# Four message-passing layers on one core: the node updates of layers two to four regroup their sums

### Which function is being tuned?

```python
# layers two to four, a = node_vec1, agg = segment sum of messages
sc_s = s @ sc_ws * a * _inv(S_IN);  sc_v = einsum('nci,cd->ndi', v, sc_wv) * a * _inv(V_IN)
o_s, o_v = (agg through lin2) * a
# second:  update = cos(angle) * sc + sin(angle) * conv,  angle from agg and a
# third:   update = sc + alpha * conv, conv a mean over the edges
# fourth:  pre = sc + o
scalars = silu(pre_s[:, :64]);  gates = sigmoid(pre_s[:, 64:96])
update = concatenate([scalars, (gates[:, :, None] * pre_v).reshape(n, 96)], -1)
x = _layernorm(x + update)      # mean and variance over the 160 values
```

### Which lines change?

In the second and third stages VectorE itself forms scaled aggregate plus row, in four `scalar_tensor_tensor` operations, one for each row group, and then product times coefficient plus that, in four more; ScalarE's scaled copies and GpSimd's sum go away. In the fourth stage TensorE adds the aggregate in PSUM through two products with the identity, ScalarE takes the sigmoid from PSUM with the attribute as scale, in four operations, and VectorE multiplies product, attribute and gate in eight; `R3`, VectorE's sum and GpSimd's multiply go away.

```diff
-                def times_attr(tr): ...
-                def plus_row(tr): ...
-                def scaled_aggregate(tr): ...
-                def before_gates(tr): ...
...
                 def gates(tr):
-                    ac.wait_ge(S["gate_in"], cnt(ph, "gate_in", tr))
-                    ac.activation(SGN[tr.b][:, :, :], R3[tr.b][:, :, 96:192], ACT.Sigmoid).then_inc(S["sig_done"], 1)
+                    b, q = tr.b, tr.m
+                    ac.wait_ge(S4["nldx"][q], node_dma(l, tr, PERX))
+                    ac.wait_ge(S["ob_full"], cnt(ph, "ob_full", tr))
                     for j in range(T):
+                        o = 192 * (j % 2)
+                        last = ac.activation(SGN[b][:, j, :], NPO[b][:, j // 2, o + 96:o + 192], ACT.Sigmoid,
+                                             scale=X[q][:, j, ATTR:ATTR + 1])
+                    last.then_inc(S["sig_done"], 1)
...
+                    if l == 3:
+                        pe.wait_ge(S4["nlda"][tr.m], node_dma(l, tr, PERA))
+                        for k in range(2):
+                            dst = NPO[b][:, k, 0:2 * w].rearrange("p (t f) -> p t f", t=2)
+                            pe.matmul(dst, ident[:, :], AG[tr.m][:, 2 * k:2 * k + 2, 0:w], start=True, stop=True)
                     for j in range(T):
                         o = w * (j % 2)
                         pe.matmul(NPO[b][:, j // 2, o + 32:o + w], NT[b][:, j * NP:(j + 1) * NP], nwm[l][:, :],
-                                  start=True, stop=True)
+                                  start=l < 3, stop=True, skip_group_check=l == 3)
...
                 def update(tr):
+                    if l in (1, 2):
+
+                        ve.wait_ge(S4["nlda"][q], node_dma(l, tr, PERA))
+                        ve.wait_ge(S["co_done"], cnt(ph, "co_done", tr))
+                        for j in range(T):
+                            ins = ve.scalar_tensor_tensor(T2B[b][:, j, :], AG[q][:, j, 0:F], co[b][:, T + j:T + j + 1],
+                                                          x[:, j, 0:F], op0=ALU.mult, op1=ALU.add)
+                        ins.then_inc(S["t2_done"], 1)
+                        ve.wait_ge(S["t2_done"], cnt(ph, "t2_done", tr))
...
-                        ve.tensor_tensor(by_bank(r, 0, F), ob(b, 0, F), k4, ALU.mult).then_inc(S["ob_used"], 1)
+                        for j in range(T):
+                            ins = ve.scalar_tensor_tensor(r[:, j, 0:F], NPO[b][:, j // 2, F * (j % 2):F * (j % 2) + F],
+                                                          k[:, j:j + 1], T2B[b][:, j, :], op0=ALU.mult, op1=ALU.add)
+                        ins.then_inc(S["ob_used"], 1)
                         ve.wait_ge(S["ob_used"], cnt(ph, "ob_used", tr))
-                        ve.wait_ge(S["t2_done"], cnt(ph, "t2_done", tr))
-                        c.step(ve.tensor_tensor(r[:, :, 0:F], r[:, :, 0:F], T2B[b][:, :, :], ALU.add))
...
-                        ve.tensor_tensor(r3[:, :, 96:F], r3[:, :, 96:F], SGN[b][:, :, 0:CS], ALU.mult)
+                        for j in range(T):
+                            ve.scalar_tensor_tensor(r[:, j, 0:CS], NPO[b][:, j // 2, 192 * (j % 2) + 96:192 * (j % 2) + F],
+                                                    x[:, j, ATTR:ATTR + 1], SGN[b][:, j, 0:CS],
+                                                    op0=ALU.mult, op1=ALU.mult)
+                        for j in range(T):
+                            ins = ve.scalar_tensor_tensor(
+                                r[:, j, CS:F].rearrange("p (c d) -> p d c", d=3),
+                                NPO[b][:, j // 2, 192 * (j % 2):192 * (j % 2) + 96].rearrange("p (d c) -> p d c", d=3),
+                                x[:, j, ATTR:ATTR + 1], bc(SGN[b][:, j, CS:96].unsqueeze(1), (NP, 3, CV)),
+                                op0=ALU.mult, op1=ALU.mult)
+                        ins.then_inc(S["ob_used"], 1)
+                        ve.wait_ge(S["ob_used"], cnt(ph, "ob_used", tr))
+
+                        ve.tensor_tensor(r[:, :, 0:CS], r[:, :, 0:CS], x[:, :, 96:F], ALU.add)
+                        rv = r[:, :, CS:F].rearrange("p t (c d) -> p t d c", d=3)
+                        c.step(ve.tensor_tensor(rv, rv, x[:, :, 0:96].rearrange("p t (d c) -> p t d c", d=3), ALU.add))
```

More of the change, by code:

```diff
@@ L120 @@
                          agn_done=int(_l == 0), ang_done=int(_l in (1, 2)), xr_done=int(_l > 0), sin_done=int(_l == 1),
-                         coef_done=int(_l == 1), co_done=int(_l in (1, 2)), ag_done=int(_l in (1, 2)),
-                         t2_done=int(_l in (1, 2)), gate_in=int(_l == 3),
+                         coef_done=int(_l == 1), co_done=int(_l in (1, 2)),
+                         t2_done=int(_l in (1, 2)),
                          sig_done=int(_l == 3), gpn=3)
@@ L126 @@
                     E2=dict(d_in=2, d_post=5), E3=dict(d_in=2, d_post=5),
-                    N0=dict(d_norm=2, dve=1, gp=0), N1=dict(dve=2, gp=0, d_norm=7), N2=dict(dve=2, gp=2, d_norm=1),
-                    N3=dict(dve=3, gp=0, d_norm=0)).items():
+                    N0=dict(d_norm=2, dve=1, gp=0), N1=dict(dve=1, gp=0, d_norm=7), N2=dict(dve=1, gp=2, d_norm=1),
+                    N3=dict(dve=2, gp=0, d_norm=0)).items():
     PER[_ph].update(_n)
@@ L452, in gnn_kernel @@
         T2B = AGN
-        R3 = pair("R3", [NP, T, 192])
         SGN = pair("SGN", [NP, T, 96])
@@ L477, in gnn_kernel @@
             "r_done", "rstd_done", "y_done", "agn_done", "ang_done", "sin_done", "t2_done", "coef_done", "co_done",
-            "ag_done",
-            "gate_in", "sig_done", "a_done", "xr_done", "dve", "gp", "gpn", "d_norm", "d_in", "d_post",
+            "sig_done", "a_done", "xr_done", "dve", "gp", "gpn", "d_norm", "d_in", "d_post",
             "d_fin")}
@@ L891, in attr_out @@
                     gp.tensor_copy(Y[q][:, :, ATTR], src).then_inc(S["a_done"], 1)
[L893 to L902, removed]
                 def coefs(tr):
@@ L926, in coefs @@
                     c.end()
[L928 to L933, removed]
                 if l in (1, 2):
                     coefs(Trip(0, 0))
-                    plus_row(Trip(0, 0))
-                if l == 3:
-                    times_attr(Trip(0, 0))
                 def node_trip(tr):
-                    if l == 3 and tr.has(1, NTRIPS):
-                        times_attr(tr.shift(1))
                     if l in (1, 2) and tr.has(1, NTRIPS):
@@ L948, in node_trip @@
                         node_rstd(tr.shift(-1))
-                    if l in (1, 2) and tr.has(1, NTRIPS):
-                        plus_row(tr.shift(1))
                 trips(gp, NTRIPS, node_trip, NBUF)
@@ L1125, in sines, with gates @@
                     ac.activation(sc8[b][:, :], angr[b][:, :], ACT.Sin).then_inc(S["sin_done"], 1)
-                def scaled_aggregate(tr):
+                def gates(tr):
                     b, q = tr.b, tr.m
-                    ac.wait_ge(S["co_done"], cnt(ph, "co_done", tr))
+                    ac.wait_ge(S4["nldx"][q], node_dma(l, tr, PERX))
+                    ac.wait_ge(S["ob_full"], cnt(ph, "ob_full", tr))
                     for j in range(T):
[L1132 to L1136, removed]
-                    ac.wait_ge(S["gate_in"], cnt(ph, "gate_in", tr))
-                    ac.activation(SGN[tr.b][:, :, :], R3[tr.b][:, :, 96:192], ACT.Sigmoid).then_inc(S["sig_done"], 1)
+                        o = 192 * (j % 2)
+                        last = ac.activation(SGN[b][:, j, :], NPO[b][:, j // 2, o + 96:o + 192], ACT.Sigmoid,
+                                             scale=X[q][:, j, ATTR:ATTR + 1])
+                    last.then_inc(S["sig_done"], 1)
                 if l:
@@ L1148, in _ @@
                     sines(Trip(0, 0))
-                if l in (1, 2):
-                    scaled_aggregate(Trip(0, 0))
                 if l == 3:
@@ L1162, in node_trip @@
                         gates(tr.shift(1))
-                    if l in (1, 2) and tr.has(1, NTRIPS):
-                        scaled_aggregate(tr.shift(1))
                     if tr.has(-2, NTRIPS):
@@ L1834, in angles @@
                     c.end()
[L1836 to L1842, removed]
                 def update(tr):
@@ L1873, in update @@
                             k = x[:, :, ATTR]
-                        k4 = bc(k.rearrange("p (b t) -> p b t", b=2).unsqueeze(3), (NP, 2, 2, F))
-                        ve.tensor_tensor(by_bank(r, 0, F), ob(b, 0, F), k4, ALU.mult).then_inc(S["ob_used"], 1)
+                        for j in range(T):
+                            ins = ve.scalar_tensor_tensor(r[:, j, 0:F], NPO[b][:, j // 2, F * (j % 2):F * (j % 2) + F],
+                                                          k[:, j:j + 1], T2B[b][:, j, :], op0=ALU.mult, op1=ALU.add)
@@ L1876, in update @@
+                        ins.then_inc(S["ob_used"], 1)
                         ve.wait_ge(S["ob_used"], cnt(ph, "ob_used", tr))
```

(8 more changed lines are left out.)

### What does the profiler show before the change?

How to read it: one execution, slowest core, us unless ns; L and a number is a source line. 1 busy time by engine, 2 the same in 40 slices (tenths; PEclk the granted TensorE clock), 3 DMA queues, 4 the chain that set the end, 5 groups by cost and what they waited for, 6 DMA issues and landing times.

```text
span 5779.6 us, 96082 instructions
## 1 busy us (share of the span) xinstructions
PE 4073.7 (70%) x19079; PEld 3130.0 (54%) x19079; DVE 4085.8 (71%) x12820; ACT 2488.5 (43%) x5292; POOL 3973.4 (69%) x4703
## 2 busy tenths in 40 slices
PE   2688888888846667776555577775555799976665
PEld 1466666666645545444555544444555455546655
DVE  2588888888869964544988845454666566658998
ACT  0233333333325543332666633333777444434555
POOL 2577777777624468886666678886888777766666
PEclk9687777777877878887655578887777899986666
DMA  5411111111158842222455422223565322225555
GB/s 182 133 36 35 35 35 35 35 35 36 30 136 232 234 109 53 53 53 72 153 164 164 151 59 55 55 55 106 185 185 185 79 60 62 61 57 179 182 182 164
DMA packets 760876, 594.36 MB, mean 103 GB/s; under 512 B 307759, under 2 KB 643135, under 8 KB 760720
## 3 DMA queue, kind: packets, MB, share of 16 engines
q1 hardware_dynamic: 603152, 449.29, 26.5%
q0 software_dynamic: 157568, 143.55, 10.5%
HBM read 361.87 MB, written 245.17 MB: 105 GB/s over the span
## 4 chain that ended last, share of the span: by engine, by line
DVE 30%; issue 20%; PE 19%; POOL 16%; DMA 6%; ACT 4%; SPq 3%; POOLq 1%; DVEq 1%; ACTq 0%
POOL agg L822 6%; PE ps L1176 5%; DVE nbs L1892 4%; PE ps L1260 3%; POOL G L792 3%; DVE R L1885 3%; DMA agg<-OUT,scid 3%; PE ps L1286 2%; DVE angk L1825 2%; POOL nrs L876 2%; PE ps L1348 2%; DMA es_in<-in_edge_attr 2%; SPq L680 2%; PE ps L1290 1%; DVE R L1878 1%
## 5 line engine op out<-in xcount | busy, mean ns | idle before, releaser
L822 POOL DMA_INDIRECT agg<-OUT,scid x800 | 1045.1, 1306 | 327.2 <-issue 255.6
L1561 DVE TENSOR_TENSOR PR<-ps,WT 128x500 f32<-128x500 f32 (+1 forms) x500 | 329.7, 676 | 710.6 <-PE ps L1348 689.9
L1176 PE MATMUL ps<-ident,X 128*128 128x128 f32 x1176 | 270.6, 373 | 693.2 <-ACT XR L1116 660.8
L1400 PE MATMUL ps<-nwm,WT 128*128 128x128 f32 (+1 forms) x3136 | 678.0, 385 | 5.2 <-DVE R L1875 4.2
L1400 PEld LDWEIGHTS ps<-nwm,WT 128*128 128x128 f32 x3136 | 627.5, 285 | 7.8 <-ACT WT L1107 5.7
L792 POOL DMA_INDIRECT G<-tab_a,gidx x400 | 519.2, 1298 | 136.3 <-issue 128.2
L1286 PE MATMUL ps<-rb,PR 128*125 128x193 f32 (+2 forms) x1600 | 540.4, 425 | 95.0 <-ACT O L1040 43.0
L1176 PEld LDWEIGHTS ps<-ident,X 128*128 128x128 f32 x1176 | 178.1, 188 | 734.7 <-issue 734.6
L792 POOL DMA_INDIRECT Y<-in_x,gidx x300 | 413.8, 1379 | 208.5 <-issue 208.2
L876 POOL TENSOR_TENSOR nrs<-nrs,mhalf 128x4 f32<-128x4 f32 x392 | 420.3, 1072 | 71.8 <-POOL nrs L875 71.8
L1176 PE MATMUL ps<-ident,es_in 125*16 125x125 f32 (+2 forms) x800 | 154.3, 329 | 365.0 <-DMA es_in<-in_edge_attr 359.9
(11 more groups left out here) (257 smaller groups left out, 10720.8 us busy)
## 6 DMA issues: line engine op xcount, KB each, us to landing
X<-tab_a SPq DMA_DIRECT2D x196, 322.0 KB, 3.6
agg<-zeros SPq DMA_DIRECT2D x24, 1568.0 KB, 19.1
AG<-agg SPq DMA_DIRECT2D x98, 384.0 KB, 3.0
tab_a<-Y SPq DMA_DIRECT2D x100, 322.0 KB, 4.0
AG<-agg SPq DMA_DIRECT2D x98, 328.0 KB, 4.4
AG<-agg SPq DMA_DIRECT2D x98, 324.0 KB, 3.4
AG<-agg SPq DMA_DIRECT2D x98, 322.0 KB, 3.3
X<-tab_b SPq DMA_DIRECT2D x98, 322.0 KB, 3.8
```

The lines of the kernel that those rows point to most:

```text
L822: gp.indirect_dma_start(agg[:, :], bass.IndirectOffsetOnAxis(ap=scid[b][:, j:j + 1], axis=0), OUT[b][:, j, :], None, bounds_check=AROWS - ...
L1176: return pe.transpose(dst, src, ident[0:parts, 0:parts])
L1400: pe.matmul(NPO[b][:, j // 2, o + 32:o + w], NT[b][:, j * NP:(j + 1) * NP], nwm[l][:, :], start=True, stop=True)
L1561: ve.tensor_tensor(PR[c][0:w, :], psF[0:w, c, 0:EC], wT[tr.b][c][0:w, 0:EC], ALU.mult)\
```

### How long did it take before?

| | |
|---|---|
| time, median of three | 5783.19 us (5777.97 to 5790.87) |
| profiled execution, its span | 5781.43 us, 5779.6 us |
| busy in the span | DVE 4085.8 us (71%), PE 4073.7 (70%), POOL 3973.4 (69%), ACT 2488.5 (43%) |
| chain that ended last | DVE 30%, issue 20%, PE 19%, POOL 16% |
| 128x640 operations of VectorE in one trip of the second stage, L1875 and L1878 | 0.82 and 0.83 us |
| GpSimd's 128x640 sum, L932, in the same trip | 1.43 us |
| ScalarE's four scaled copies, L1132, in the same trip | 1.39 us |
| GpSimd's 128x768 multiply, L900, and VectorE's 128x256 multiply, L1883, in one trip of the fourth | 1.49 and 0.41 us |

### Did it help?

Faster: a run takes 3.6% less time than it did.

The changed kernel takes 5574.07 us (median of four runs, 5563.64 to 5584.82) against 5780.58 us before on the same chip: a ratio of 0.9643, 95% interval 0.9625 to 0.966, some 206 us less. The profiled execution took 5563.64 us, its span is 5561.8 us.

The account below looks back on a forecast made before the run. VectorE was taken to bound the second and fourth stages, GpSimd the third. Terms of -10, -50 and -70 us made -130 us together, for 5,650 us, between 5,570 and 5,725.

Parts of the forecast that it names:

- Second stage, forecast -10 us: Second stage, VectorE-bound: about 1.2 us back without GpSimd's add, row-group operations 2.7 us in all; net -0.1 us a trip.
- Third stage, forecast -50 us: Third stage: GpSimd, the bound, loses 1.43 us; VectorE becomes the bound at about 4.8 us; -0.5 us a trip.
- Fourth stage, forecast -70 us: Fourth stage: VectorE's 3.15 us becomes 2.0, TensorE gains four passes, denser work raises the clock; 5.0 us a trip.
- The strongest way to the other side: Fourth-stage TensorE stays at lower level, +120 us; row-group operations 0.40 us, second stage +40, third nothing; about 5,940; slower: 0.04.

### Why was the prediction right in direction and range, and short by 76 us?

The measured time is 5574 us where 5650 was forecast, 4 us inside the fast edge of the range from 5570 to 5725. One of the four runs, at 5563.64, lies outside it, so that the range held is in part luck: the fourth stage was misjudged.

**The main cause.** GpSimd's two wide operations, a 1.43 us sum in the second and third stage and a 1.49 us multiply in the fourth, left the kernel. With these alone cut to one column in the old kernel, and nothing regrouped, it took 5432.6 us against 5776.3: 344 us less, more than the change's 206. With a GpSimd sum of that size put back into the changed kernel, on a tile nobody reads, it took 5792.4 us. The arrangement that replaces them, which does the work that the cut left out, gives back part of what their going is worth: 0.94 us a trip in the second stage, 0.47 in the third, none in the fourth.

**Second stage, forecast -10 us, measured -14.** The step was that the eight-column `angk` operation, 1.39 us before, would come back to 0.17 once GpSimd's sum is gone, and that eight row-group operations in place of two wide ones would eat nearly all of it. `angk` takes 0.17 us now; the eight cost 0.32 each, 2.5 us in all against the 1.65 of the two (estimate 0.34 and 2.7). Both steps hold, but that the sum came so near is in part luck. The 1.2 us expected back were read from a median; on average `angk` gave back 0.99 us (count, then busy us, mean ns, idle before; the kernel before and the changed one):

```profile
L1825 DVE TENSOR_SCALAR angk<-angk 128x8 f32<-128x8 f32 x98 | 113.9, 1162 | 3.4
...
L1796 DVE TENSOR_SCALAR angk<-angk 128x8 f32<-128x8 f32 x98 | 16.8, 171 | 3.4
```

Over the stage VectorE's busy time fell by 0.27 us a trip, and its idle time rose by 0.13, for which the sum had no term: the second four of the eight wait 0.2 us a trip for the first four. With GpSimd's sum cut to a column and the two wide operations kept, the trip was 4.96 us; with the row-group operations it is 5.90.

**Third stage, forecast -50 us, measured -66.** The step was that GpSimd bounds the trip, loses 1.43 us, and VectorE becomes the bound at 4.8 us. It did, at 4.69: VectorE is busy 88.10 of 100 us, and TensorE waits for VectorE. The waits of the changed kernel between 4180 and 4300 us (us in total, times, longest) show it; VectorE's own are 0.5 us at the longest.

```profile
DVE R L1847 <- DVE AGN L1818: 4.9, 25, 0.2
...
PE ps L1371 <- DVE R L1847: 41.7, 26, 3.0
```

The size was off by 0.11 us a trip. Putting a GpSimd sum back into the changed kernel brought the trip to 5.33 us, near the old 5.36, but by another way: GpSimd was busy 75.27 us of 100 and not full, and a four-column operation of VectorE, held up by the sum, took 0.78 us on average in place of 0.14.

**Fourth stage, forecast -70 us, measured -122: the step that missed.** The prediction let VectorE do 4.5 us a trip, which it does (4.46; the eight short operations take 1.86 us against an estimate of 2.0), and then set the trip at 5.0, near the sum of TensorE's 3.6 us and about 1.2 us for four new passes at a mean clock, as if TensorE would become the bound. The passes were even priced low: they have 384 columns each and not 320, and took 1.56 us a trip at the higher level. But the clock did not stay in the middle. It was granted at 1.00 through the stage, and at 1.00 TensorE's work with the new passes is 80.40 us of 100, or 3.6 us a trip, where the smaller work took 77.61 of 120, or 3.7, at 0.62. Without the products with the identity the trip is the same 4.46 us at a clock of 0.82. TensorE was no bound; the 0.54 us a trip added for it is 53 us of the 76 that the forecast was short. Another 20 lie in the two stages above, 4 and 16.

**The strongest way to the other side**, a kernel slower than before at 5,940 us, needed TensorE at its lower level, 1.2 GHz, in the fourth stage, and 0.40 us for a row-group operation. Neither came: TensorE ran at its higher level, and the operations, which overlap in a row, came every 0.32 us though one takes 0.38 from start to end.

**Why GpSimd held VectorE up.** Before, GpSimd's 128x768 multiply ran from 5505.63 to 5507.12 us in one trip, and VectorE's 128x384 multiply, begun at 5505.70, ended at 5507.53, 0.41 us behind it. With GpSimd's part cut to a column the same VectorE operation took 0.55 us in place of 1.82. The Trainium skill, "SBUF — State Buffer", section "Who interferes with whom", says that a VectorE instruction with two SBUF inputs contends with a GpSimd instruction that reads SBUF, that a tensor_scalar can too in a two-port mode, where whoever issues first keeps the shared ports for the whole instruction and the other fully blocks, and that one with at most one SBUF input outside those modes does not contend. The traces agree: the two-input multiply lost 1.27 us to GpSimd's 1.49, `angk`, a tensor_scalar, lost 1.22 us at the median to a sum of 1.43, and the mean-and-variance operation kept its 1.00 us for four under a spare GpSimd sum of 1.25 us. That it was the overlap in time, and no wait for GpSimd's result, is shown by the spare sum, whose tile nobody reads.

### What carries over to other kernels?

A tiny VectorE operation with a large duration (here 1.39 us for eight columns), or one that takes several times as long as its like (1.82 us for 384 columns beside 0.41 for 256), is a reason to look at what GpSimd runs at that moment; price the removal of GpSimd's operation first, alone, before a new arrangement is credited with the gain. Where a wide GpSimd operation has to stay, try to place it under VectorE operations that read one SBUF operand: four such operations kept their 1.00 us together here. Added TensorE work in a stage that another engine bounds can be free: here the trip was 4.46 us with the added products at a clock of 1.00, and without them at 0.82. Read the stretch's clock and busy time together, and do not price added work at the old clock alone.

### What was not expected of the hardware?

TensorE did more work in the same busy time. In the fourth stage the added products take 153.0 us over the stage (1.56 us a trip), yet TensorE is busy 3.54 us a trip over the stage, where it was 3.56 before, with the granted clock at 1.00 where it was 0.66 over the stage (0.62 in the stretch read above). With the trip as short but without those products the clock was 0.82 and TensorE was busy 69.10 us of 100; with the products and a trip of 5.63 us it was 0.88 at 73.90 us of 100. Both the short trip and the products went with a higher clock, and only together they gave the higher level throughout. The group of these products in the changed kernel:

```profile
L1368 PE MATMUL ps<-AG,ident 128*128 128x384 f32 x392 | 153.0, 513 | 84.0 <-DVE R L1859 79.3 <-issue 4.7
```

A GpSimd sum that nobody waits for cost the fourth stage 1.17 us a trip, three quarters of the 1.57 us that it took itself in one trip, and the second stage only 0.39 us of its 1.25, by what VectorE ran at that time: a two-input operation of 384 columns in the fourth, in the second mostly operations with one input and then a two-input one of four columns.
